# A fused graph-attention and mixture-of-experts kernel: in the unmasked attention, values kept on chip, ones rows by ScalarE, reciprocals in columns, multiplies on GpSimd

**Profile.** One profiled execution on the slowest core, in us unless ns is written; L12 is line 12 of the kernel. 1 busy time (PEld: TensorE's weight loads), 2 busy tenths in 40 slices (PEclk: granted clock), 3 DMA queues, 4 the chain that ended last, 5 costly groups with the idle time before them and its releaser, 6 DMA issues. The chain is left out here.

```text
span 1689.0 us, 32783 instructions
## 1 busy us (share of the span) xinstructions
PE 1459.6 (86%) x12526; PEld 673.7 (40%) x12527; DVE 1089.6 (65%) x2278; ACT 947.0 (56%) x1130; POOL 997.8 (59%) x526
## 2 busy tenths in 40 slices
PE   5588799999999999999866899999999874629996
PEld 2243344443444444434531233333333222527775
DVE  5366577776777677623527788888888619725553
ACT  2244688888888888894210166666666660103332
POOL 2000388878888887794571177776776788242332
PEclk9799999999999999999876699999999997559999
DMA  9933302021120202020582002120211025131110
GB/s 218 283 107 108 80 7 57 8 57 32 38 57 7 57 7 57 2 94 7 172 264 69 7 9 45 33 45 14 45 33 27 14 60 130 50 97 47 55 44 11
DMA packets 92040, 107.95 MB, mean 64 GB/s; under 512 B 50572, under 2 KB 69966, under 8 KB 91184
## 3 DMA queue, kind: packets, MB, share of 16 engines
q1 hardware_dynamic: 66112, 60.32, 13.6%
q0 software_dynamic: 19088, 38.72, 9.7%
q10 hardware_dynamic: 6688, 6.82, 1.2%
HBM read 83.17 MB, written 33.86 MB: 69 GB/s over the span
## 5 line engine op out<-in xcount | busy, mean ns | idle before, releaser
L714 POOL TENSOR_TENSOR arena<-arena 128x1024 f32<-128x1024 f32 x208 | 492.0, 2365 | 264.6 <-ACT arena L924 238.0
L761 POOL TENSOR_TENSOR arena<-arena 128x1024 f32<-128x1024 f32 x128 | 302.8, 2381 | 184.7 <-ACT arena L872 171.5
L1133 PE MATMUL ps<-arena 128*64 128x512 f16 (+1 forms) x3072 | 387.9, 383 | 19.8 <-DVE amax L1524 14.3
L1524 DVE CUSTOM_DVE_ANT_0 arena<-ps,arena 128x512 bf16<-128x512 f32 x512 | 341.0, 691 | 90.9 <-PE ps L1133 90.2
L872 ACT ACTIVATE arena<-ps 128x1024 f32<-128x1024 f32 x256 | 261.5, 1025 | 214.5 <-PE ps L1035 208.0
L1638 DVE TENSOR_REDUCE amax<-ps 128x1 f32<-128x512 f32 x512 | 331.8, 685 | 60.8 <-PE ps L1035 56.6
L1035 PE MATMUL ps<-arena 96*32 96x512 f16 (+1 forms) x4096 | 302.8, 399 | 41.7 <-DVE amax L1638 33.6
L1133 PEld LDWEIGHTS ps<-arena 128*64 128x64 f16 (+1 forms) x3072 | 171.7, 109 | 315.9 <-issue 134.9
L924 ACT ACTIVATE arena<-ps 128x1024 f32<-128x1024 f32 x256 | 261.2, 1020 | 64.3 <-PE ps L1133 58.3
L902 ACT ACTIVATE ps<-arena 128x1024 f32<-128x1024 uint8 x258 | 265.1, 1028 | 10.8 <-PE ps L1183 2.7
L1232 PE MATMUL ps<-arena 128*64 128x512 f32 x1024 | 265.3, 597 | 4.4 <-ACT arena L924 4.1
(11 more groups left out here) (158 smaller groups left out, 1480.4 us busy)
## 6 DMA issues: line engine op xcount, KB each, us to landing
arena<-in_L_ffn_W POOLq DMA_DIRECT2D x32, 512.0 KB, 4.5
arena<-in_adj POOLq DMA_DIRECT2D x16, 512.0 KB, 20.5
arena<-gnn_q SPq DMA_DIRECT2D x21, 256.0 KB, 4.9
gnn_q<-arena SPq DMA_DIRECT2D x16, 256.0 KB, 6.9
gnn_k<-arena SPq DMA_DIRECT2D x16, 256.0 KB, 4.5
gnn_v<-arena ACTq DMA_DIRECT2D x16, 256.0 KB, 4.4
arena<-gnn_v SPq DMA_DIRECT2D x8, 512.0 KB, 6.0
arena<-in_L_ffn_W POOLq DMA_DIRECT2D x16, 256.0 KB, 4.5
```

The costliest lines, as they stand in the source:

```text
L714: pool.tensor_tensor(total, first, A.p[:, n % RING, :], ALU.add).then_inc(A.s.summed, 1)
L761: pool.tensor_tensor(F.sum[:, qp, g // 2 % 2, :], tiles[0], tiles[1], ALU.add).then_inc(F.s.summed, 1)
L1133: m = pe.matmul(bank[c:c + A.dim, :], weights[:, c:c + A.dim], moving, start=start, stop=stop, skip_group_check=onto)
L1524: nc.vector.tensor_tensor_reduce(out=A.junk[:, u % 2, :], in0=bank, in1=mask_rows[:, qt, mb * BLOCK:(mb + 1) * BLOCK], scale=1.0, scalar=- ...
```

**Old kernel.**

- time, median of 3: 1690.99 us (1687.29 to 1691.24)
- profiled execution, its own time: 1690.79 us
- span in the profile: 1689.0 us
- TensorE (PE) busy: 1459.6 us, 86%
- VectorE (DVE) busy: 1089.6 us, 65%
- GpSimd (POOL) busy: 997.8 us, 59%
- ScalarE (ACT) busy: 947.0 us, 56%

**Computes.**

```python
x = x + graph_attention(layernorm(x), adj)                 # masked, 8 heads of 64
y = layernorm(x)
q = (y @ Wq + bq); k = (y @ Wk + bk); v = (y @ Wv + bv)    # 8 heads of 32, N = 2048
scores = einsum('bqhd,bkhd->bhqk', q, k) / sqrt(32)
attn = softmax(scores, axis=-1)
o = einsum('bhqk,bkhd->bqhd', attn, v) @ Wo + bo
h = layernorm(y + o, ln1_g, ln1_b)
probs = softmax(h @ gate_W + gate_b); idx = argmax(probs)
out = (gelu(h @ W1[idx] + b1[idx]) @ W2[idx] + b2[idx]) * max(probs)
x = x + out
```

**Patch.** Values are added to their bias straight into one tile of 128x16x256 on chip (at 108 KB, in the upper half of the place of the second weights), and TensorE reads each head's 32 columns from there; the stores and loads of values are gone. The three ones rows are written by ScalarE, two ahead of the projections. For heads 0 to 6 the denominators are moved by DMA from four rows of 512 into a 128x16 tile, VectorE takes one reciprocal of it, and DMAs store it to memory and broadcast it back to 128x512; GpSimd then multiplies, at step 14. Head 7 keeps the division on VectorE, now with one reciprocal for each half. Of the 16 loads of second weights 8 stay in the attention and 8 are started after it.

```diff
-RECIP_STEP, O_STEP = 9, 13
+RECIP_STEP, O_STEP = 10, 14
...
-        F.v = [at(148 + 2 * i, [P, T, 32], F32) for i in range(2)]
+        F.v = at(108, [P, T, D], F32)
...
+        F.den_cols = sb("ffn_denominator_columns", [P, 16], F32)
+        F.d.r = dram("ffn_reciprocals", [4, BLOCK], F32)
...
-                for i in range(2):
-                    sp.wait_ge(F.s.v_stored[i], 16 * T // 2)
-                for h in range(2):
-                    load_values(F, h, h)
...
+                def denominators_to_columns(h):
+
+                    sp.wait_ge(F.s.den_out, 2 * h + 2)
+                    for k in range(4):
+                        sp.dma_start(F.den_cols[32 * k:32 * k + 32, :],
+                                     F.r[32 * k:32 * k + 1, :].rearrange("a (p c) -> a p c", c=16)).then_inc(F.s.den_in, 16)
+                    sp.wait_ge(F.s.recip, h + 1)
+                    sp.dma_start(F.d.r.rearrange("k (p c) -> (k p) c", c=16), F.den_cols[:, :]).then_inc(F.s.recip_out, 16)
+
+                def reciprocals_to_rows(h):
+
+                    sp.wait_ge(F.s.recip_out, 16 * (h + 1))
+                    for k in range(4):
+                        sp.dma_start(F.r[32 * k:32 * k + 32, :], F.d.r[k, :].partition_broadcast(32))\
+                            .then_inc(F.s.recip_in, 16)
...
-                        if h + 1 < HEADS:
-                            load_values(F, h + 1, (h + 1) % 2)
+                        denominators_to_columns(h - 1)
...
                     if h >= 1:
+                        reciprocals_to_rows(h - 1)
                         for qp in range(2):
                             store_head(h - 1, qp)
...
-                if s % 8 == 4 and s // 8 < W:
-                    c = s // 8
-                    pool.dma_start(chunk(w2h, c).rearrange("p (a b) -> p a b", b=D), second_weights(c)).then_inc(s_w2h, 16)
-
-            pool.wait_ge(s_w2h, 16 * W)
+                if s % 8 == 4 and s // 8 < W // 2:
+                    high_in(s // 8)
+                h, t = s // T - 1, s % T
+                if t == O_STEP and 0 <= h < HEADS - 1:
+                    pool.wait_ge(F.s.recip_in, 64 * (h + 1))
+                    pool.wait_ge(F.s.acc_out, 2 * h + 2)
+                    for stored in F.s.o_stored:
+                        pool.wait_ge(stored, 32 * h)
+                    pool.tensor_tensor(F.o, F.acc, F.r, ALU.mult).then_inc(F.s.evac, 1)
+
             pool.wait_ge(F.s.pv, F_END)
+            for c in range(W // 2, W):
+                high_in(c)
...
+            def ones_row(i):
+
+                nc.scalar.activation(F.ones_row[i], ones[96:97, 0:1].to_broadcast([1, N]), ACT.Copy)\
+                    .then_inc(F.s.ones_row, 1)
+
+            ones_row(0)
+            ones_row(2)
             for k in range(FD_QK):
                 high_half(F, D_GNN, k)
-            for t in range(T):
-                store_values(F, t)
-            act.wait_ge(s_const, 2)
+            for i in range(2):
+                act.wait_ge(F.s.qk_stored[i], F.store_step * F.chunks)
+            ones_row(1)
...
-                            m = pe.matmul(ps[32 * quarter:32 * quarter + 32, 4, :], F.v[h % 2][:, kt, :],
+                            m = pe.matmul(ps[32 * quarter:32 * quarter + 32, 4, :], F.v[:, kt, 32 * h:32 * h + 32],
...
                 for t in range(T):
                     dve.wait_ge(F.s.v_full, t + 1)
-                    if t >= 2:
-                        dve.wait_ge(F.s.v_stored[t % 2], 16 * (t // 2))
-                    nc.vector.tensor_tensor(v_st[:, t % 2, 0:D], ps[:, 4 + t % 2, 0:D], bias_v, ALU.add)\
-                        .then_inc(F.s.v_out, 1)
-                for i in range(2):
-                    dve.wait_ge(F.s.qk_stored[i], F.store_step * F.chunks)
-                for i in range(3):
-                    nc.vector.memset(F.ones_row[i], 1.0).then_inc(F.s.ones_row, 1)
+                    nc.vector.tensor_tensor(F.v[:, t, :], ps[:, 4 + t % 2, 0:D], bias_v, ALU.add).then_inc(F.s.v_out, 1)
...
-                        if RECIP_STEP <= t < RECIP_STEP + NB:
-                            n = t - RECIP_STEP
-                            reciprocal(every, slice(n * P, (n + 1) * P), 2 * h + 2)
-                        if t == O_STEP:
-                            head_out(h, every, NB * (h + 1), 2 * h + 2, F.s.o_stored)
+                    if t == RECIP_STEP and 0 <= h < HEADS - 1:
+                        dve.wait_ge(F.s.den_in, 64 * (h + 1))
+                        nc.vector.reciprocal(F.den_cols[:, :], F.den_cols[:, :]).then_inc(F.s.recip, 1)
```

More of the change, by code:

```diff
@@ L318, in fused_graph_ffn @@
         F.s.recip = sem("ffn_reciprocal")
+        F.s.den_in = sem("ffn_denominators_in_columns")
+        F.s.recip_out = sem("ffn_reciprocals_stored")
+        F.s.recip_in = sem("ffn_reciprocals_in_rows")
+        F.den_cols = sb("ffn_denominator_columns", [P, 16], F32)
+        F.d.r = dram("ffn_reciprocals", [4, BLOCK], F32)
         F.loads = 4
@@ L370, in fused_graph_ffn @@
         s_w_split = sem("expert_weights_split")
-        s_w2h = sem("second_weights_high_in")
+        s_w2h = [sem(f"second_weights_high_in{i}") for i in range(2)]
         s_hsum = sem("attention_residual")
@@ L761, in add_pair, with high_in @@
                 pool.tensor_tensor(F.sum[:, qp, g // 2 % 2, :], tiles[0], tiles[1], ALU.add).then_inc(F.s.summed, 1)
+            def high_in(c):
+                pool.dma_start(chunk(w2h, c).rearrange("p (a b) -> p a b", b=D), second_weights(c))\
+                    .then_inc(s_w2h[c // (W // 2)], 16)
             for s in range(F_END):
@@ L775, in _ @@
                 n = W + c
+                if c % (W // 2) == 0:
+                    pool.wait_ge(s_w2h[c // (W // 2)], 16 * W // 2)
                 pool.wait_ge(s_w_in[n % 2], 16 * (n // 2 + 1))
@@ L953, in _ @@
             act.wait_ge(s_fw, 16 * 10)
+            act.wait_ge(s_const, 2)
+            def ones_row(i):
[3 more added lines that the diff above has]
+            ones_row(2)
             for k in range(FD_QK):
                 high_half(F, D_GNN, k)
-            for t in range(T):
-                store_values(F, t)
-            act.wait_ge(s_const, 2)
+            for i in range(2):
+                act.wait_ge(F.s.qk_stored[i], F.store_step * F.chunks)
+            ones_row(1)
             nc.scalar.activation(primer[:, 0:1], ones[:, 0:1], ACT.Exp)
@@ L1074, in values @@
                         h, kt = divmod(g, T)
-                        if kt == 0:
-                            pe.wait_ge(F.s.rest[h % 2], 16 * (h // 2 + 1))
                         if kt == 0 and h >= 1:
@@ L1413, in _ @@
             pe.wait_ge(s_w_split, 2 * 2 * EXPERTS + 2 * EXPERTS)
-            pe.wait_ge(s_w2h, 16 * 2 * EXPERTS)
+            for i in range(2):
+                pe.wait_ge(s_w2h[i], 16 * EXPERTS)
             turn(0, 0)
@@ L1677, in second_attention @@
                 negate(0, 0)
-                every = slice(0, P)
                 for s in range(F_END):
@@ L1684, in second_attention @@
                     h, t = s // T - 1, s % T
-                    if 0 <= h < HEADS - 1:
-                        if RECIP_STEP <= t < RECIP_STEP + NB:
-                            n = t - RECIP_STEP
-                            reciprocal(every, slice(n * P, (n + 1) * P), 2 * h + 2)
-                        if t == O_STEP:
-                            head_out(h, every, NB * (h + 1), 2 * h + 2, F.s.o_stored)
+                    if t == RECIP_STEP and 0 <= h < HEADS - 1:
+                        dve.wait_ge(F.s.den_in, 64 * (h + 1))
+                        nc.vector.reciprocal(F.den_cols[:, :], F.den_cols[:, :]).then_inc(F.s.recip, 1)
                 h = HEADS - 1
                 for qp in range(2):
-                    rows = slice(64 * qp, 64 * qp + 64)
-                    reciprocal(rows, slice(0, BLOCK), 2 * h + qp + 1)
-                    head_out(h, rows, NB * h + qp + 1, 2 * h + qp + 1, F.s.o_stored[qp:qp + 1])
+                    rows, outs = slice(64 * qp, 64 * qp + 64), 2 * h + qp + 1
+                    dve.wait_ge(F.s.den_out, outs)
+                    nc.vector.reciprocal(F.r[rows, :], F.r[rows, :]).then_inc(F.s.recip, 1)
+                    dve.wait_ge(F.s.recip, h + qp + 1)
+                    dve.wait_ge(F.s.acc_out, outs)
+                    dve.wait_ge(F.s.o_stored[qp], 32 * h)
+                    nc.vector.tensor_tensor(F.o[rows, :], F.acc[rows, :], F.r[rows, :], ALU.mult).then_inc(F.s.evac, 1)
             def scale_mask(t):
```

**Predicted.** Two limits in turn: TensorE waiting for VectorE at the second attention's start, then TensorE's pace, interrupted by VectorE, in heads 1 to 6. Sum: 1691 - 20 - 20 + 2 = 1653 us; predicted 1652 us, range 1637 to 1670.

**After the run.** Run time went down by 3.0%.

| | before | after |
|---|---|---|
| time, median | 1691.12 us (1687.29 to 1692.38) | 1641.04 us (1640.03 to 1641.55) |
| ratio | | 0.9703, 95% interval 0.9688 to 0.9719 |
| span in the profile | 1689.0 us | 1639.5 us |
| first maximum of the unmasked attention | 901.33 us | 874.93 us |
| row of maxima of head 2 sent | 1036.72 us | 1010.24 us |

The kernel is 50 us faster. The gain comes in two places: 26.4 us are there at the first maximum, and five heads between the two rows of maxima give 19.8 us more (279.06 us became 259.27). With the sixth head it is 49.6 us (the second row of maxima of head 7 is sent at 1343.89 us before and at 1294.31 after), and it stays within 0.2 us of that at the first token placed and at the end.

A forecast was written before the change was run, and what follows sets the result against it.

The forecast's parts named there:

- Start: Start of the second attention: TensorE's waits for VectorE, 14.1 us for value staging and 8.0 us for ones rows, go; gain 20 us.
- The cut for ScalarE: Start of the attention: 20 us claimed, a little under the 22.1 us of waits, as ScalarE writes two ones rows before the projections.
- Heads: Heads 1 to 6: TensorE, setting the pace, loses some 3.3 us a head to VectorE's reciprocals and multiply; six give 20 us.
- Reciprocals: Heads 1 to 6: about 0.3 us lost at each of four 0.94 us reciprocals; the small one left costs next to nothing.
- The slower outcome: Seven heads: GpSimd stalls 6 us or more each if reciprocal transfers need some 19 us; end near 1700 us; slower 0.06.
- Tail: After the attention: GpSimd's 34.94 us stand before token placement should cover eight new weight loads; 2 us added for contention.

**Why the prediction was right in direction and range, and short on both terms.**

The kernel went from 1691 to 1641 us. The forecast was 1652 us within 1637 to 1670, as the sum (1653 us) of 20 us at the start of the attention, 20 us in six heads, and 2 us given back behind it. In the profiles these three were 26.4, 23.2 and 0.2 us.

**Main cause of the outcome.** Somewhat over half of the gain, 26.4 us of 50, is the start of the attention, and most of that is TensorE's wait for two staging buffers of values, with the lower clock that went with it. With the stores, loads and staging buffers alone put back into the changed kernel it took 1661.7 us, 20.7 us more; with the stores kept but nobody waiting for them, 1643.8 us. The ones rows are the smaller part: with the three memsets alone back on VectorE the kernel took 1646.0 us, 5.0 us more. The other half, some 23 us, comes from the heads, by the narrow reciprocals and by the later slot of the multiply.

**Start: the mechanism held, the term was 26 us and not 20.** It was taken from TensorE's waits of 14.1 us for staging buffers and 8.0 us for the ones rows, cut by two for ScalarE's new work, with the keys expected near 878 us as the next limit. What it left out is what the waits did to TensorE's clock. Two stretches of the kernel before (us, busy time of TensorE, its weight loads, VectorE, ScalarE, GpSimd; granted clock, DMA share, GB/s):

```profile
866.00:872.00 6.00, 6.00 (x15) 4.23 (x16) 1.27 (x3) 0.00 (x0) 5.54 (x5) 0.58 0.81 243
...
878.00:884.00 6.00, 3.83 (x8) 2.35 (x8) 0.78 (x2) 0.00 (x0) 3.85 (x4) 0.50 1.02 299
```

The clock was 0.58 and 0.50 of full speed there (the lower level, 1.2 GHz, for most or all of the stretch). The value products by themselves, before and after (busy time of TensorE and of its weight loads; granted clock, DMA share, GB/s):

```profile
857.90:893.50 35.60, 21.44 (x64) 15.23 (x64) 0.71 0.80 242
```

```profile
858.00:873.00 15.00, 14.08 (x64) 12.02 (x64) 1.00 0.89 267
```

The same 64 products kept TensorE busy for 21.4 us at a mean clock of 0.71; after the change it was 14.1 us at 1.00. These 7.4 us stand in no row of waits. A wait of 1.8 us for the keys came in their place. It was so short because the keys were there at 874.5 us: their loads were issued from 865.8 us on, not at 868 to 869. With the keys at 878 us the start would have given some 23 us (an estimate from the first maximum, which was at 901.3 us and comes 0.4 us behind the keys). The cut for ScalarE was not needed: its two early activations took 3.70 us, but the first eviction of the projections came only 0.1 us later, once the 0.65 us by which the whole stage already lay later in that profile is taken off.

**Heads: the size was near, the reason for its largest part was wrong.** The forecast put 3.3 us on each of six heads, 2.1 us of them because VectorE would be rid of a 2.87 us multiply that TensorE waited for. Four of the periods did shrink by 3.3 us (55.14 to 51.85). But the engine was not the point. With the multiply put back on VectorE at its new step the changed kernel took 1640.9 us, the same time, and the multiply 0.68 us. In the kernel before it had cost 2.87 us because it began 0.08 us behind a GpSimd addition of 2.38 us and stood until that ended. Six of the seven multiplies there were like this; the seventh began 0.29 us ahead of an addition and took 0.69 us. With only the step of the multiply changed from 13 to 14, the kernel before went from 1689.9 to 1671.5 us: 18.4 us for one number, more than a third of the whole gain. Moving the multiply to GpSimd bought nothing that a later step on VectorE would not have bought. The Trainium skill's page "SBUF — State Buffer", section "SBUF: two separate sides", says that a VectorE operation with two inputs in SBUF and a GpSimd operation that reads SBUF exclude each other for a whole instruction, and that the later one stands. The trace agrees: the multiply, 0.68 us by itself, ended 0.57 us behind the addition. Where the multiply came first (with the later step in the kernel before), GpSimd's pair of additions took 4.99 us instead of 4.71, which is 0.28 us for 0.41 us that the multiply still had to run.

**Heads: a cost that was not foreseen.** Two of the six periods before were 56.8 us, not 55.1. In one of them, TensorE's 2.12 us wait for VectorE was followed by a lower clock:

```profile
1102.00:1105.00 3.00, 1.12 (x16) 0.21 (x8) 3.00 (x2) 1.03 (x1) 2.03 (x1) 1.00 0.68 87
1105.00:1108.00 3.00, 2.75 (x32) 1.05 (x36) 2.04 (x4) 1.02 (x1) 0.77 (x1) 0.76 0.35 87
1108.00:1111.00 3.00, 3.00 (x36) 1.01 (x28) 1.54 (x3) 1.02 (x1) 2.54 (x2) 0.67 0.02 5
1111.00:1114.00 3.00, 2.85 (x50) 1.10 (x44) 2.61 (x5) 2.47 (x3) 1.41 (x1) 1.00 0.00 0
```

TensorE had been busy for 1.12 of 3 us; then the clock was at the lower level for a part of six microseconds, and the head took 1.7 us longer (56.82 against 55.14). The second such head shows 0.63 and 0.80 after the wait. Together that is 3.4 us, and 6 x 3.3 + 3.4 = 23.2 us is what the heads gave. Why the other four heads with the same wait kept their clock, no run here shows.

**Reciprocals: about as forecast.** The estimate was 0.3 us for each of four in a head, 1.2 us in all. With the four wide reciprocals back the changed kernel took 1647.2 us, 6.1 us more, which is 1.0 us a head if all of it lies there; the period of a head grew by 0.75 us. It stands in no row of waits: TensorE waited 6.7 us in all for VectorE with them and 6.9 us without. One reciprocal of 128x16 takes 0.23 us, where four of 128x128 took 3.75 us.

**The slower outcome did not come about.** The forecast allowed for an end near 1700 us, if GpSimd had to stand in each head for the store and the broadcast of the reciprocals, at some 19 us for the two. By the table of DMA issues the store landed in 1.4 us and the broadcasts in 2.0 (medians), and GpSimd went from its addition to the multiply without a gap.

**Tail: 0.2 us and not 2.** The eight weight loads behind the attention used GpSimd's slack: its wait before the token placement fell from 34.94 to 25.77 us. The division of head 7 is the same in both kernels, a reciprocal of 64x512 and a multiply for each half. From the start of its last multiply to the first token placed took 86.0 us before (1399.42 to 1485.41) and 86.2 after (1349.75 to 1435.95). The multiply became shorter, as this time it met no GpSimd `TENSOR_TENSOR`; before, then after:

```profile
1399.42 2.31 DVE L1663 TENSOR_TENSOR arena<-arena 64x512 f32<-64x512 f32 x1
...
1399.04 2.14 POOL L733 TENSOR_TENSOR arena<-arena 128x1024 f16<-128x1024 f32 x1
```

```profile
1349.75 0.69 DVE L1715 TENSOR_TENSOR arena<-arena 64x512 f32<-64x512 f32 x1
...
1344.53 5.98 POOL L782 DMA_DIRECT2D arena<-in_L_ffn_W  x8
```

That is 1.6 us less; what follows, up to the first token, took 1.8 us more (85.5 against 83.7 us). The 2 us of contention that were forecast may be these, but no run put the eight loads back alone.

**What to carry to other kernels.**

Where a VectorE operation with both inputs on chip takes far longer than its size tells (2.87 us for 0.68 here), look what GpSimd started just before it, and try the next step before moving the work to another engine. Price a wait of TensorE by what its clock does afterwards too: busy time that shrinks when waits go (21.4 to 14.1 us) belongs to the gain. Where results are staged through few buffers, the wait for a free one, and not the traffic, can be the cost: take it away alone before counting bytes.

**What was not expected of the hardware.**

- The same 128x512 multiply on VectorE took 0.68 us beside a resting GpSimd and 2.87 us when it began 0.08 us after the start of a GpSimd addition; on GpSimd it took 1.27 us.
- A single wait of 2.1 us in otherwise dense work was followed by a lower granted clock of TensorE in two heads of six, at 1.7 us each. With these waits gone the clock stayed at 1.00.
- 2 MB of stores that nobody waits for moved the median by 2.8 us, within the intervals, but in one of four executions the key loads came late and the time was 1649.1 us. Whether the stores delayed them was not shown.
